# Gather of a graph layer: eight rounded-and-low places of eighteen instead of four, through four reused buffers

### What does this kernel compute?

```python
def _L1_gnn_ref(x, src, dst, W, b, gamma, beta):
    agg = jax.ops.segment_sum(x[src], dst, num_segments=n)
    indeg = jax.ops.segment_sum(jnp.ones(dst.shape, dtype=x.dtype), dst, num_segments=n)
    h = jnp.where(indeg[:, None] > 0, agg, x)
    h = jnp.einsum('nd,od->no', h, W) + b
    h = jax.nn.relu(h)
    mean = jnp.mean(h, axis=0)
    var = jnp.var(h, axis=0)
    h = (h - mean) * jax.lax.rsqrt(var + BN_EPS) * gamma + beta
    return h
...
x = _layernorm(x + _L0_gnn_ref(...), axis=-1)
x = _layernorm(x + _L1_gnn_ref(x, src, dst, ...), axis=-1)
```

### What does the change do?

In layer 1 eight places (1, 3, ..., 15) are split in place of four (1, 3, 5, 7), so ten stay whole in place of fourteen. `rows_hi` and `rows_lo` keep four buffers, used in turn (`k % BUFFERS`), and ScalarE may round row k only when TensorE has used row k - 4. Four rows in place of two are made for the next pair ahead of it (`EARLY`). VectorE counts the edges of the first tile before it makes that tile's later low rows, and counts those of the second between two groups of low rows; the last low rows come after the selection of the next tile. ScalarE's rounding is spread around `high_part`, `load_own` and `read_product`. Layer 0 keeps its order and its eight buffers.

```diff
@@ -42,7 +42,8 @@
         assert self.CHUNKS % self.SLOTS[0] == 0
         self.PARTS = 6
         self.PART_BLOCKS = [-(-(self.CHUNKS // slots) // self.PARTS) for slots in self.SLOTS]
-        self.SPLIT = (8, 4)
+        self.SPLIT = (8, 8)
+        self.SPLIT_BUFFERS = (8, 4)
         self.BLOCK = 4
 
         self.KD = d // P
@@ -425,8 +426,9 @@
     PIECE_AT = {14 + n * 22 // 15 if layer == 0 else 16 + n: n for n in range(PIECES)}
     assert len(PIECE_AT) == PIECES and max(PIECE_AT) <= 2 * WINDOW
 
-    EARLY = 4 if layer == 0 else 2
-    assert EARLY <= SPLIT
+    EARLY = 4
+    BUFFERS = z.SPLIT_BUFFERS[layer]
+    assert EARLY <= BUFFERS and SPLIT % BUFFERS == 0
     with ExitStack() as ctx:
         sb = lambda name, shape, dt=F32: ctx.enter_context(nc.sbuf_tensor(f"{name}_{layer}", shape, dt))
         sem = PhaseSemaphores(nc, ctx, f"gather{layer}")
@@ -440,7 +442,7 @@
             assert EARLY_SLOTS <= z.W2_SLOTS
         else:
             ring = m.ring
-        rows_hi, rows_lo = sb("rows_hi", [P, SPLIT, z.D], F32R), sb("rows_lo", [P, SPLIT, z.D], F32R)
+        rows_hi, rows_lo = sb("rows_hi", [P, BUFFERS, z.D], F32R), sb("rows_lo", [P, BUFFERS, z.D], F32R)
         select = [sb(f"select{h}", [P, WINDOW - SPLIT, z.NT]) for h in range(2)]
         select_r = [sb(f"select_r{h}", [P, SPLIT, z.NT], F32R) for h in range(2)]
         local = [sb(f"local{h}", [P, WINDOW]) for h in range(2)]
@@ -690,8 +692,9 @@
                 def low_rows(v, h, first, a, b):
                     for k in range(min(a, SPLIT), min(b, SPLIT)):
                         dve.wait_ge(split_hi, SPLIT * (2 * v + h) + k + 1)
-                        nc.vector.tensor_tensor(rows_lo[:, k, :], of_chunk(dve, first, SPLIT_AT[k]),
-                                                rows_hi[:, k, :].bitcast(F32), ALU.subtract).then_inc(split_lo, 1)
+                        nc.vector.tensor_tensor(rows_lo[:, k % BUFFERS, :], of_chunk(dve, first, SPLIT_AT[k]),
+                                                rows_hi[:, k % BUFFERS, :].bitcast(F32), ALU.subtract
+                                                ).then_inc(split_lo, 1)
 
                 def read_sums(reads, tile, h):
 
@@ -747,8 +750,6 @@
                         pair = dve.snap(before, min_val=0, max_val=z.PAIRS - 1)
                         first = dve.snap(first0, min_val=0, max_val=z.CHUNKS - WINDOW + 1)
                         next_pair = within(dve, (v + 1) // groups, z.PAIRS, "v counts below pairs times groups")
-                        if layer == 1:
-                            low_rows(v, 0, first, EARLY, SPLIT)
                         read_sums(v, tiles(pair, 1), 1)
                         second = first_chunk(dve, tiles(i, 1), g)
                         if layer == 0:
@@ -760,11 +761,13 @@
                             read_sums(v, tiles(i, 0), 0)
                         else:
                             counts(v, 0)
+                            low_rows(v, 0, first, EARLY, SPLIT)
                             low_part(v)
                             selection(v, 1, tiles(i, 1), second)
-                            low_rows(v, 1, second, 0, SPLIT)
+                            low_rows(v, 1, second, 0, 4)
                             read_sums(v, tiles(i, 0), 0)
                             counts(v, 1)
+                            low_rows(v, 1, second, 4, 6)
                         following = first_chunk(dve, tiles(next_pair, 0), dve.snap((v + 1) % groups))
                         selection(v + 1, 0, tiles(next_pair, 0), following)
                         if layer == 0:
@@ -775,8 +778,10 @@
                             low_rows(v + 1, 0, following, 2, EARLY)
                             statistics(v, pair, 6, KM).then_inc(stats_done, 1)
                         else:
-                            low_rows(v + 1, 0, following, 0, EARLY)
+                            low_rows(v, 1, second, 6, SPLIT)
+                            low_rows(v + 1, 0, following, 0, 3)
                             statistics(v, pair, 0, KM).then_inc(stats_done, 1)
+                            low_rows(v + 1, 0, following, 3, EARLY)
                         dve.reg_mov(first0, following)
                         dve.reg_mov(before, i)
                 uses = dve.snap(groups * z.PAIRS)
@@ -796,7 +801,7 @@
             @block.tensor
             def _(pe):
                 nc.tensor.sem_inc(used, USED_START)
-                nc.tensor.sem_inc(split_used, SPLIT)
+                nc.tensor.sem_inc(split_used, BUFFERS)
                 nc.tensor.sem_inc(turned, 1)
                 nc.tensor.sem_inc(product_done, 1)
                 if layer == 0:
@@ -825,12 +830,12 @@
                         if p in SPLIT_AT:
                             k = SPLIT_AT.index(p)
                             pe.wait_ge(split_lo, SPLIT * tile_use + k + 1)
-                            high = nc.tensor.matmul(agg(h), select_r[h][:, k, :], rows_hi[:, k, :], start=False,
+                            high = nc.tensor.matmul(agg(h), select_r[h][:, k, :], rows_hi[:, k % BUFFERS, :], start=False,
                                                     stop=False, skip_group_check=True)
 
                             if n % 2:
                                 high.then_inc(used, 1)
-                            nc.tensor.matmul(agg(h), select_r[h][:, k, :], rows_lo[:, k, :], start=False,
+                            nc.tensor.matmul(agg(h), select_r[h][:, k, :], rows_lo[:, k % BUFFERS, :], start=False,
                                              stop=False, skip_group_check=True).then_inc(split_used, 1)
                         else:
                             if n + 1 == WINDOW and layer == 1:
@@ -951,7 +956,7 @@
                     for k in range(min(a, SPLIT), min(b, SPLIT)):
                         act.wait_ge(split_used, SPLIT * (2 * v + h) + k + 1)
                         act.wait_ge(landed, begin + (SPLIT_AT[k] + 1))
-                        high = nc.scalar.activation(rows_hi[:, k, :], of_chunk(act, first, SPLIT_AT[k]), ACT.Copy)
+                        high = nc.scalar.activation(rows_hi[:, k % BUFFERS, :], of_chunk(act, first, SPLIT_AT[k]), ACT.Copy)
                         high.then_inc(split_hi, 1)
 
                 def read_product(job, pair, b, last=False):
@@ -997,7 +1002,7 @@
                         pair = act.snap(before, min_val=0, max_val=z.PAIRS - 1)
                         first = act.snap(first0, min_val=0, max_val=MOST)
                         begin = act.snap(begin0, min_val=0, max_val=z.PAIRS * z.CHUNKS)
-                        high_rows(begin, v, 0, first, EARLY, 6)
+                        high_rows(begin, v, 0, first, EARLY, 6 if layer == 0 else 7)
                         second = first_chunk(act, tiles(i, 1), g)
                         begin1 = within(act, i * per_pair + second, z.PAIRS * z.CHUNKS, "chunks landed")
                         high_part(v)
@@ -1011,9 +1016,12 @@
                             read_product(v, pair, 1)
                             high_rows(begin1, v, 1, second, 7, SPLIT)
                         else:
-                            high_rows(begin1, v, 1, second, 0, SPLIT)
+                            high_rows(begin, v, 0, first, 7, SPLIT)
+                            high_rows(begin1, v, 1, second, 0, 4)
                             load_own(v, tiles(i, 1), 1)
+                            high_rows(begin1, v, 1, second, 4, 6)
                             read_product(v, pair, 0)
+                            high_rows(begin1, v, 1, second, 6, SPLIT)
 
                         next_pair = within(act, (v + 1) // groups, z.PAIRS, "v counts below pairs times groups")
                         following = first_chunk(act, tiles(next_pair, 0), act.snap((v + 1) % groups))
@@ -1025,8 +1033,9 @@
                             high_rows(following_begin, v + 1, 0, following, 2, EARLY)
                             read_product(v, pair, 3)
                         else:
-                            high_rows(following_begin, v + 1, 0, following, 0, EARLY)
+                            high_rows(following_begin, v + 1, 0, following, 0, 2)
                             read_product(v, pair, 1)
+                            high_rows(following_begin, v + 1, 0, following, 2, EARLY)
                         act.reg_mov(first0, following)
                         act.reg_mov(begin0, following_begin)
                         act.reg_mov(before, i)
```

### What does the profiler show before the change?

The page is one execution under the profiler, slowest core; times in us unless marked ns, Lnnn a source line. Parts: engine busy times, 40 slices in busy tenths (PEclk is TensorE's granted clock), DMA queues, the critical chain, the costliest instruction groups (busy, mean ns, idle before and its releaser), DMA issues. The chain is left out here.

```text
span 2931.1 us, 41365 instructions
## 1 busy us (share of the span) xinstructions
PE 2401.3 (82%) x9711; PEld 1589.0 (54%) x9712; DVE 1434.5 (49%) x2269; ACT 805.4 (27%) x1372; POOL 1602.8 (55%) x1731
## 2 busy tenths in 40 slices
PE   3888888887888888899997488878887787878885
PEld 2656555555555555678886344444444454444454
DVE  4444444444444444543337546455455454554548
ACT  1232222222222222355555311111111111111116
POOL 6666666666666666400002566666666666666633
PEclk9999998999899989999998699989898898989996
DMA  7676666666666666533327766666666666666668
GB/s 238 192 211 198 204 204 202 196 201 198 201 200 200 191 208 197 158 120 98 98 70 208 233 176 189 187 179 188 184 188 180 190 184 186 186 186 181 186 184 266
DMA packets 164329, 545.46 MB, mean 186 GB/s; under 512 B 30979, under 2 KB 34906, under 8 KB 159522
## 3 DMA queue, kind: packets, MB, share of 16 engines
q0 software_dynamic: 125120, 410.09, 48.6%
q1 hardware_dynamic: 17608, 78.33, 8.7%
q10 hardware_dynamic: 21544, 56.48, 5.7%
HBM read 493.18 MB, written 51.60 MB: 186 GB/s over the span
## 5 line engine op out<-in xcount | busy, mean ns | idle before, releaser
L843 PE MATMUL psum<-ring,select 128*125 x2400 | 1276.1, 633 | 67.5 <-issue 62.8
L593 POOL DMA_INDIRECT ring<-x_in,src_t x782 | 786.0, 1005 | 428.8 <-issue 213.0
L593 POOL DMA_INDIRECT ring<-x_d,src_t x782 | 757.4, 969 | 428.4 <-issue 219.3
L693 DVE TENSOR_TENSOR rows_lo<-ring,rows_hi 128x512 fp32r<-128x512 f32 x606 | 394.1, 688 | 593.8 <-ACT rows_hi L954 449.1
L879 PE MATMUL psum<-sumsT_hi,w_hi 128*128 128x250 f32 x1248 | 587.0, 470 | 114.9 <-DVE sumsT_lo L716 60.1
L843 PEld LDWEIGHTS psum<-ring,select 128*125 128x125 f32 x2400 | 433.2, 199 | 270.1 <-issue 237.4
L954 ACT ACTIVATE rows_hi<-ring 128x512 fp32r x606 | 351.4, 623 | 425.0 <-issue 317.7
L828 PE MATMUL psum<-rows_hi,select_r 128*125 128x512 f32 x600 | 376.0, 627 | 46.3 <-DVE rows_lo L693 24.4
L879 PEld LDWEIGHTS psum<-sumsT_hi,w_hi 128*128 128x128 f32 x1248 | 250.3, 201 | 288.5 <-issue 218.3
L879 PE MATMUL psum<-sumsT_lo,w_hi 128*128 128x250 f32 x1248 | 363.3, 291 | 52.0 <-issue 50.8
L879 PE MATMUL psum<-sumsT_hi,w_lo 128*128 128x250 f32 x1248 | 363.8, 292 | 40.3 <-issue 40.2
(11 more groups left out here) (189 smaller groups left out, 2208.3 us busy)
## 6 DMA issues: line engine op xcount, KB each, us to landing
hidden_d<-of_layer ACTq DMA_DIRECT2D x25, 1000.0 KB
act_f<-hidden_d SPq DMA_DIRECT2D x24, 1000.0 KB
ring<-x_in,src_t POOLq DMA_INDIRECT x782
ring<-x_d,src_t POOLq DMA_INDIRECT x782
sums<-x_in ACTq DMA_DIRECT2D x50, 224.0 KB
sums<-x_d ACTq DMA_DIRECT2D x50, 224.0 KB
rows_r<-x_in SPq DMA_DIRECT2D x6, 1120.0 KB
x_d<-rows_r SPq DMA_DIRECT2D x6, 1120.0 KB
```

The source lines that it names most:

```text
L593: nc.gpsimd.indirect_dma_start(slot(c % S), None, table, bass.IndirectOffsetOnAxis(ap=index_of(c), axis=0)).then_inc(gathered[c % S], 16)
L693: nc.vector.tensor_tensor(rows_lo[:, k, :], of_chunk(dve, first, SPLIT_AT[k]), rows_hi[:, k, :].bitcast(F32), ALU.subtract).then_inc(split ...
L843: whole = nc.tensor.matmul(agg(h), select[h][:, WHOLE_AT.index(p), :], of_chunk(pe, first, place), start=False, stop=n + 1 == WINDOW, skip ...
```

### What were the times without the change?

| | before |
|---|---|
| median of 3 runs | 2938.25 us (2932.14 to 2938.77) |
| profiled execution: its time, span | 2932.91 us, 2931.1 us |
| gather of layer 1 | about 1660 us to 2850 us of the span |
| TensorE, VectorE busy over the span | 82%, 49% |
| ScalarE, GpSimd busy over the span | 27%, 55% |
| mean granted clock of TensorE | 0.905 |

### Did it help?

New time over old: 1.0066, so slower.

| | before | after |
|---|---|---|
| median of 10 runs each | 2936.44 us (2929.06 to 2938.77) | 2951.78 us (2944.40 to 2967.55) |
| ratio, 95% interval | | 1.0066 (1.0045 to 1.0087) |
| span of the profiled execution | 2931.1 us | 2952.9 us |
| layer 1, start of the first to start of the last gather (from the trace) | 1175.0 us | 1189.8 us |
| mean granted clock | 0.905 | 0.895 |

A forecast was written before the change was run, and what follows sets the result against it. No engine was full in layer 1; TensorE, the heavier, and GpSimd were tied by the ring. Of about 90 us saved on TensorE a little over 55 were taken: 2938 - 56 = 2882 us, between 2845 and 2932 us.

The forecast's parts named there:

- the gain that was forecast: Whole kernel: a little over 55 of the 90 us saved on TensorE in layer 1, 2938 - 56 = 2882 us.
- the four buffers: Rounded and low rows of layer 1: with four buffers and the counts between, a few rows come late; no size given.
- what the change takes from TensorE: Layer 1 matmuls: 0.42 us saved a place, 84 us over 200 places, about 90 us at the clock of 0.90.
- a shorter tile on TensorE comes through in part: Layer 1: TensorE being the heavier engine, its saving shortens the time by a little over 55 of 90 us.
- two engines tied by the ring: Layer 1: TensorE, busy 327 of 400 us, and GpSimd, a gather every 1.51 us, are tied, TensorE being heavier.
- GpSimd's waits of 174 us in 1000: Layer 1 gathers: GpSimd needs 1.25 us each but makes one every 1.51 us, waiting for slots or something remote.
- VectorE has room: Layer 1: 200 more low rows of 0.69 us, 138 us in all, fit on VectorE, about half used.
- The way to the other side: First tile's last low row, ahead of the sums' low part, waits for its chunk: 25 x 4 us, about 2950 us; slower 0.10.

### Why was the prediction wrong?

**The main cause, in one paragraph.** Layer 1 makes a gather every 1.50 us, and that pace did not follow TensorE's work. With TensorE's saving given alone (four places a tile at half width, 0.43 us each, nothing added) the kernel took 0.9993 of before (0.9976 to 1.0010). So the gain that was forecast was never there to be had. What is left of the change is its cost, 0.66%. With eight buffers in place of four, and rows of half width to make room for them, 0.18% of it was left; so the cost lies in the waits for the four buffers, in ScalarE's added work or in the gathers that the added low rows lengthen, and the runs part these three only roughly.

**Right: what the change takes from TensorE.** The prediction put a split place at 0.44 to 0.46 us against 0.88 whole. After the change a whole and a split place still take 1.33 us together, and TensorE was busy 768 us in 1000 in place of 818. For the 656 gathers of this window 0.42 us a place promises 70 us, not 50; the granted clock makes the difference, as it went from 0.90 to 0.88, and 768 us at 0.88 are 751 us at 0.90, a fall of 67 us.

**Wrong: that a shorter tile on TensorE comes through in part.** This is the step that failed. The prediction read TensorE's 82% busy as the heavier of two engines tied by the ring, GpSimd's waits of 174 us in 1000 as time that TensorE's saving would in part give back, and so took a little over 55 of 90 us off the time, 2882 us. The runs gave 0 of 86 us for that saving alone, and 2951.78 us for the change. The trace of before shows the pace. Between its waits GpSimd starts a gather every 1.25 us, and 67 waits of 3.0 us come between runs of about 12 gathers:

| layer 1, from the traces | waits over 0.5 us | their sum | first to last gather |
|---|---|---|---|
| before | 67 | 201 us | 1175.0 us |
| the change | 68 | 193 us | 1189.8 us |
| TensorE's saving alone | 64 | 187 us | 1160.8 us |
| two slots less | 64 | 180 us | 1162.9 us |
| half the bytes | 63 | 201 us | 1173.3 us |

(The last three ran on other chips, so only numbers and sums of waits are compared.) 782 gathers at 1.25 us are 978 us, 83% of the layer of 1175 us (the prediction took 1185), and the waits are most of the rest. Neither a lighter TensorE nor a shorter ring nor half the bytes changed their number by more than four.

The table says one thing more. The change's layer is 14.8 us longer, but its waits are 7 us shorter: what grew is the gathers' own time, by which they exceed 0.945 us each, from 16 to 39 us in all. That this alone is the loss is not borne out. Every low row made twice on the kernel before brought the excess to 30 us at an unchanged time (0.9997, 0.9980 to 1.0014), and the change with its later low rows cut to 64 columns had an excess of 17 us, 66 waits of 197 us in sum, and still lost 0.47%. Longer gathers and waits take each other's place, so the single traces do not tell where the 0.66% enters.

The Trainium skill, Perfetto Trace Analysis, section Identifying the Most-Contended Engine, warns that the share of busy matmul time is no good measure of how close TensorE is to its limit and points to its weight loads; here these were busy 464 us in 1000 while matmuls were at 818, and TensorE indeed did not set the time. Its section What "DMA-bound" means lists, among the things that can bind, the engine that issues the DMAs and writes their descriptors; that the time stays when the bytes are halved would fit this, but GpSimd was busy 639 us in 1000 there and not all the time, so the runs do not show that it binds alone.

**What those waits look like.** By the trace they are not plain waits for a late matmul. In the kernel before, this is a pair whose sums TensorE turned at 1993.4 to 1994.4 us (timelines of TensorE, ScalarE and GpSimd):

```profile
1993.37 1.05 PE L861 MATMUL psum<-ident,sums 125*128 125x125 f32 x8
```

```profile
1988.82 1.15 ACT L954 ACTIVATE rows_hi<-ring 128x512 fp32r x2 [1.23 <-issue]
2008.35 0.59 ACT L944 ACTIVATE sumsT_hi<-psum 128x500 fp32r<-128x500 f32 x1 [18.37 <-DMA ring<-x_in,src_t]
```

```profile
2005.26 0.94 POOL L593 DMA_INDIRECT ring<-x_d,src_t  x1 [0.31 <-issue]
2006.51 0.95 POOL L593 DMA_INDIRECT ring<-x_d,src_t  x1 [0.30 <-issue]
2011.36 0.95 POOL L593 DMA_INDIRECT ring<-x_d,src_t  x1 [3.90 <-remote]
```

ScalarE, free since 1990.0 us, needs only the transposes, yet begins at 2008.35 us, 0.9 us after GpSimd had ended a run of gathers. The releaser named in that row is a DMA of layer 0, long done, so the name can't be trusted. It is no single case: in 14 of the 25 pairs ScalarE begins over 4 us after the turn, and in 12 of the 14 it begins inside a wait of GpSimd of over 0.5 us, though such waits are 17% of the layer. After the change it is again 14 of 25, but only 5 of them begin inside such a wait; over all eleven traces it is 86 of 134. Where the trace of the kernel before keeps the times of TensorE's signals, 60 of 61 bunches of three or more within half a microsecond come inside such a wait, about 2 us after a gather ends, and the next gather starts 0.8 to 1.0 us later. (Some of this must be so, as it is such a signal that ends a gather's wait.) So word of TensorE's work often seems to reach the other engines only when the gathers pause, and how soon the work was done would then matter little. That fits the missing gain, but it is an argument from the traces: no kernel was run with the gathers themselves changed in number or place. The profile models the ends of matmuls; still, in the pair above four of TensorE's signals that slots are used arrive within 0.2 us, from 2010.50 us on, where each stands for two places, 0.88 us apiece when whole, which speaks for late signals and not for late matmuls. Why they are late stays open.

**Wrong in its weight: the four buffers.** The prediction said that a few rows would come late and that four buffers fit. This is how long ScalarE's program stood at the wait for a free buffer, from the times of its sequencer's instructions in the traces (1750 to 2750 us):

| kernel | that wait | ratio to before |
|---|---|---|
| new order, four split places | 2 us | 1.0017 (0.9996 to 1.0039) |
| eight split places, eight buffers, rows of 256 columns | 14 us | 1.0018 (0.9999 to 1.0036) |
| the change, later places taken whole | 513 us | 1.0078 (1.0048 to 1.0108) |
| eight split places, low part made earlier | 525 us | 1.0049 (1.0027 to 1.0072) |
| the change | 529 us | 1.0066 (1.0045 to 1.0087) |
| eight split places, short later low rows | 565 us | 1.0047 (1.0027 to 1.0066) |

The four kernels in which eight split places share four buffers are all slower than before; the two others are not clearly so. Among the four the wait and the loss do not go together. The kernel with eight buffers also has shorter rows on three engines. That TensorE's part of this is worth nothing was shown by itself. Short later low rows, with four buffers, left a loss of 0.47% where the change has 0.66%, a difference that the intervals do not clear of noise. ScalarE's shorter rows were not run by themselves. So by the medians 0.29% lies between that kernel and the one with eight buffers, and the buffers are the likeliest cause of it, but this is argued and not shown. The new order holds a quarter of the loss by its median, its interval reaching from nothing to 0.39%.

**Right, but of no weight: VectorE has room.** 200 more low rows on VectorE alone, every one of the kernel before made twice, gave 0.9997 (0.9980 to 1.0014), although the mean gather took 984 ns beside them and 969 ns in the kernel before on its chip.

**The way to the other side: its delay was right, its time was luck.** The prediction's rival was the last low row standing ahead of the sums' low part, at 4 us a pair, which would eat a real saving of 90 us and give about 2950 us. That part did end 4 us later after the turn, 11.8 in place of 7.8 us on the mean. But with the low part made ahead of the last two low rows, which took 3.4 us of the 4 away, the ratio was still 1.0049 (1.0027 to 1.0072), not clearly below the change's 1.0066: most of the delay lay beside the path. The time came out at 2951.78 us by another way, as there was no saving to be eaten.

### What carries over to other kernels?

Before counting a saving on the busiest engine, take that engine's work away in part and time it: one kernel with four matmuls a tile at half width settled here what a sum of row times could not. Where a stream of transfers goes at a fixed cadence with regular pauses, price a change by what it does to that cadence, not by busy shares. Buffers used in turn add a signal between two engines that the writer has to wait for; count how often it will ask, and how late the answer comes. And where a row names a releaser that was long done, look for the wait at which the engine's sequencer stood.

### What did the runs show of the hardware?

- **Word of TensorE's work can come late beside a run of gathers.** By the traces 1 us of transposes was followed up to 18 us later by the engine that waited for it, and in 134 of 275 pairs by over 4 us; 86 of these 134 ended inside a pause of the gathers of over 0.5 us, where such pauses are 13 to 18% of the layer.
- **Less work on TensorE came with a lower granted clock.** In the same window TensorE was busy 818 us at 0.90 before, 768 us at 0.88 after the change, 768 us at 0.87 with its saving alone and 725 us at 0.84 with rows of half width (2.4 GHz is 1). So the busy time falls by less than the work.
- **Low rows lengthen the gathers that they meet.** Of the 100 gathers of layer 1 that took over 1.0 us after the change, 98 overlapped a low row; the sum over 0.945 us each was 39 us after and 16 before, and 30 with nothing changed but every low row made twice. The Trainium skill, SBUF — State Buffer, section SBUF: two separate sides, says that VectorE and GpSimd share a pair of ports under an exclusive lock, which a VectorE instruction with two SBUF inputs may also take, against a GpSimd instruction that reads SBUF; a low row has two such inputs. The trace agrees in direction, while the time did not move with it when only low rows were added.
